# A graph network with a feed-forward block on one core: each layer projects before it sums

## The chip, the core and the metric

The program runs on one core of a Trainium2 chip. Its time is the device time of one execution in microseconds (us). The profile is one execution recorded by the hardware profiler. TensorE is PE there (PEld are its weight loads), VectorE is DVE, ScalarE is ACT, GpSimd is POOL, and SyncE, which here only issues transfers, is SP.

## What is computed

x has 50000 rows of 256 features; src and dst hold 12500 pairs drawn at random and are used here as a graph (the reference concatenates both directions and self loops to 75000 edges).

```python
def _gcn_conv(x, W, b, row, col, val, n):
    h = x @ W
    msg = val[:, None] * h[col]
    out = jax.ops.segment_sum(msg, row, num_segments=n)
    return out + b
...
for W, b in ((W0, b0), (W1, b1), (W2, b2)):
    val = _gcn_norm(row, col, n)
    x = jax.nn.relu(_gcn_conv(x, W, b, row, col, val, n))
...
x = x + gnn(layernorm(x))
x = x + ffn(layernorm(x)[None])[0]
```

val is a product of one factor per row and one per column, so it splits into dinv (row) and cinv (column). The feed-forward block computes logits of 8 heads with 64 slices from the normalised rows, a softmax over the slices of each head (slice weights, 512 a row), sums of the normalised rows by slice weight (tokens), attention among the 64 tokens of each head, and gives every row its mix of the results.

## The kernel before

Rows are worked on in 391 tiles of 128. Each engine has its own instruction stream; they meet only through semaphores, and every wait is written by hand. The helper `steps` (line 61) writes each stream as a loop with a prologue and an epilogue, and `at(t, d, op)` (line 79) issues the operation op for tile t+d in iteration t. So the order of the calls inside a loop is the order of the engine, and the offsets say how far ahead of the others a step runs. A semaphore wait holds back everything behind it on its engine, transfers included.

The stages are: loading and preparing weights; ranking the edges (one-hot products on TensorE); the column degrees; `layer_norm_pass` (line 867), which normalises x, scales it by cinv and writes a table of rows to memory, in 98 groups of four tiles with four buffers (SyncE loads, ScalarE's queue stores, line 958); three times `general_pass`, which does nothing on this data, and `layer` (line 1082); `slices` (line 1505), the attention among tokens; `spread_back` (line 1634).

`layer` sums first and projects then. For each tile the own rows come by an ordinary load (line 1174) and the rows of the other ends of edges by an indirect gather that GpSimd issues (line 1248). TensorE transposes the scaled own rows and adds the gathered rows, distributed by a one-hot matrix `pick` (lines 1278 and 1282), ScalarE copies the sums out of PSUM (1461), TensorE multiplies them by the layer's weights (1297), VectorE scales by dinv and adds the bias (`with_bias`, 1356), ScalarE applies relu and cinv (1469), and SyncE stores (1185). The last layer (`fused`) goes on: residual, statistics and normalisation on VectorE with the square root on GpSimd, transposes, logits as three split products, bias addition (1407), maximum (1412), eight exponentials with row sums on ScalarE (1486), division (1426), the token products (1322), and a running sum of the slice weights on GpSimd (1231). Its weights and its sums are split into a high and a low part in the same way (1393).

What sets the order in the last layer is this list on VectorE, and ones like it on the other engines:

```python
for t in steps(dve, -5, NT + 1, B, end=NT, behind=1, ahead=5):
    at(t, 2, with_bias)
    at(t, 0, add_bias)
    at(t, 0, maximum)
    ...
    at(t, -1, invert_sums)
    at(t, 5, pick_others)
    at(t, 4, sums_low)
    at(t, -1, divide)
    at(t, 2, normalise)
```

## Time and profile before

| | |
|---|---|
| runs, us | 5658.33, 5665.74, 5677.99 (median 5665.74) |
| profiled execution, us | 5662.2 |
| its span, first to last instruction, us | 5660.4 |
| PE busy | 4941.6 us (87%) |
| PEld busy | 3923.9 us (69%) |
| DVE busy | 4554.1 us (80%) |
| ACT busy | 3036.3 us (54%) |
| POOL busy | 3182.6 us (56%) |
| moved by transfers | 875.93 MB, mean 155 GB/s |
| granted TensorE clock, mean | 0.957 of 2.4 GHz |

The shares are averages over stages that differ much: the same engine is idle in one and full in the next. "Idle before" in a row is time in which the engine stood still just ahead of an instruction, with the instruction or transfer that released it. Durations of neighbours on one engine overlap a little, so the time from one start to the next is what counts in a dense stretch.

### The profile page before, as it was taken

The numbers are of one execution on the slowest core, as the hardware profiler recorded it, in microseconds if no ns is written. First come the engines' busy times: TensorE is split into PE (matmuls) and PEld (weight loads), VectorE is DVE, ScalarE is ACT, GpSimd is POOL, SyncE is SP. The second block draws the span as 40 slices with busy tenths as digits, with TensorE's granted clock in tenths as the row PEclk, the third lists the DMA queues.
The fourth block names the chain that finished last, engine by engine and source line by source line (L and its number), as shares of the span: only waits on it lengthen the run. The fifth ranks groups of instructions, "written<-read, shape, count | busy, mean of one in ns | idle before, by whom it ended". The sixth has DMA issues, their size and how long they took to land. (4 is left out here: it accounts for less than half of the span.)

```text
span 5660.4 us, 153854 instructions
## 1 busy us (share of the span) xinstructions
PE 4941.6 (87%) x30148; PEld 3923.9 (69%) x30148; DVE 4554.1 (80%) x13641; ACT 3036.3 (54%) x10957; POOL 3182.6 (56%) x5235
## 2 busy tenths in 40 slices
PE   5999977760069998999989999999999999799999
PEld 2444432220058887888878888888888888599999
DVE  5999986659966665666679999999999999577777
ACT  3777753330034444444458887778777777333333
POOL 3666658874466665666657776667666766200000
PEclk9999989995589999999999999999999999799999
DMA  0000002219966665767744444444444444288888
GB/s 26 0 0 0 0 18 59 60 45 326 332 207 204 202 204 175 206 203 203 204 152 155 154 154 139 142 138 152 138 138 138 144 139 138 85 285 287 285 286 270
DMA packets 787874, 875.93 MB, mean 155 GB/s; under 512 B 102664, under 2 KB 655649, under 8 KB 787828
## 3 DMA queue, kind: packets, MB, share of 16 engines
q1 hardware_dynamic: 679908, 747.01, 41.6%
q0 software_dynamic: 56304, 77.18, 5.5%
q10 hardware_dynamic: 51616, 51.26, 2.6%
q8 instruction: 14, 0.23, 0.0%
q14 instruction: 32, 0.26, 0.0%
HBM read 592.86 MB, written 358.90 MB: 168 GB/s over the span
## 5 line engine op out<-in xcount | busy, mean ns | idle before, releaser
L1248 POOL DMA_INDIRECT others<-features,row x1173 | 1213.4, 1034 | 775.9 <-POOL row L1238 483.7
L1486 ACT ACTIVATE ex<-lg,nmx 128x64 f32<-128x64 f32 x3128 | 1039.2, 336 | 1.4 <-DVE nmx L1412 1.4
L1278 PE MATMUL ps_sum<-ident,scaled_own 128*128 128x128 f32 x2346 | 656.9, 280 | 378.7 <-DVE scaled_own L1163 361.6
L1282 PE MATMUL ps_sum<-pick,others 128*128 128x128 f32 x4692 | 857.0, 278 | 10.7 <-DMA others<-features,row 10.7
L1356 DVE SCALAR_TENSOR_TENSOR z<-ps_out,dinv,gb_sb 128x256 f32<-128x256 f32 x1173 | 564.6, 481 | 369.9 <-PE ps_out L1297 360.0
L1297 PE MATMUL ps_out<-gw_sb,sumT_all 128*128 128x256 f32 x3128 | 806.3, 380 | 0.0
L1282 PEld LDWEIGHTS ps_sum<-pick,others 128*128 128x128 f32 x4692 | 722.4, 194 | 35.6 <-DMA others<-features,row 11.6
L1469 ACT ACTIVATE y<-z,cinv 128x256 f32<-128x256 f32 x782 | 397.3, 508 | 649.3 <-DVE z L1356 643.1
L1322 PE MATMUL ps_tok<-xn,w 128*128 128x256 f32 x3128 | 739.3, 379 | 1.5 <-DVE w L1426 1.5
L1278 PEld LDWEIGHTS ps_sum<-ident,scaled_own 128*128 128x128 f32 x2346 | 333.0, 142 | 510.6 <-DVE scaled_own L1163 449.2
L1322 PEld LDWEIGHTS ps_tok<-xn,w 128*128 128x128 f32 x3128 | 591.4, 190 | 95.9 <-DVE w L1426 2.3
L1486 ACT ACTIVATION_READ_ACCUMULATOR ex<-lg,nmx 128x1 f32 x3128 | 594.0, 190 | 0.0
L1231 POOL TENSOR_TENSOR weight_sum<-weight_sum,w 128x512 f32<-128x512 f32 x391 | 526.1, 1345 | 89.8 <-DVE w L1426 89.8
L1297 PEld LDWEIGHTS ps_out<-gw_sb,sumT_all 128*128 128x128 f32 x3128 | 536.0, 191 | 41.0 <-ACT sumT_all L1461 0.5
L1732 ACT ACTIVATE o_wT_high<-o_psT 128x512 fp32r<-128x512 f32 x391 | 233.5, 597 | 505.1 <-PE o_psT L1709 505.1
L1461 ACT ACTIVATE sumT_all<-ps_sum 128x256 f32<-128x256 f32 x782 | 286.0, 366 | 358.6 <-PE ps_sum L1282 358.1
L971 PE MATMUL o_ps<-mix_high,o_wT_high 128*128 128x256 f32 x1564 | 470.7, 301 | 0.0
L447 ACT ACTIVATE other_hot<-tile_hot,other 128x391 f16<-128x391 f16 x588 | 365.8, 622 | 175.9 <-DVE tile_hot L538 175.9
L972 PE MATMUL o_ps<-mix_low,o_wT_high 128*128 128x256 f32 x1564 | 437.4, 280 | 0.0
L973 PE MATMUL o_ps<-mix_high,o_wT_low 128*128 128x256 f32 x1564 | 437.0, 279 | 0.0
L1744 DVE TENSOR_TENSOR o_wT_low<-o_psT,o_wT_high 128x512 fp32r<-128x512 f32 x391 | 270.4, 692 | 194.1 <-ACT o_wT_high L1732 194.1
L426 POOL TENSOR_SCALAR lane_hot<-iota,lane_col 128x128 f16<-128x128 f32 x588 | 353.7, 602 | 119.2 <-POOL lane_col L424 119.2
(266 smaller groups left out, 12709.5 us busy)
## 6 DMA issues: line engine op xcount, KB each, us to landing
own<-features SPq DMA_DIRECT2D x1173, 128.0 KB
features<-y SPq DMA_DIRECT2D x782, 128.0 KB
slice_weights<-w SPq DMA_DIRECT2D x391, 256.0 KB, 2.1
o_w<-slice_weights SPq DMA_DIRECT2D x195, 512.0 KB
x_rows<-y SPq DMA_DIRECT2D x391, 128.0 KB
xres<-in_x SPq DMA_DIRECT2D x390, 128.0 KB
o_x<-x_rows SPq DMA_DIRECT2D x195, 256.0 KB
out<-o_o SPq DMA_DIRECT2D x195, 256.0 KB
```

What stands on the lines that cost most here:

```text
L971: nc.tensor.matmul(out, high, right[0], start=start, stop=False)
L972: nc.tensor.matmul(out, high, right[1], start=False, stop=False)
L973: return nc.tensor.matmul(out, low, right[0], start=False, stop=stop)
L1231: nc.gpsimd.tensor_tensor(ws[0:n, :], ws[0:n, :], w[0:n, t.slot(B), :], ALU.add).then_inc(wsum_done, 1)
L1248: nc.gpsimd.indirect_dma_start(out=others[b][:], out_offset=None, in_=source[0:NT * P, :], in_offset=bass.IndirectOffsetOnAxis(ap=row[:, r ...
L1278: nc.tensor.matmul(ps_sum[b][:, part], scaled_own[:, q, part], ident[:], is_transpose=True, start=True, stop=False)
L1282: last = nc.tensor.matmul(ps_sum[b][:, part], others[o][:, part], pick[:, q, :], start=False, stop=True)
L1297: last = nc.tensor.matmul(ps_out[b], turned_sums[0], k["w"][:, f, :], start=first, stop=final)
L1322: last = nc.tensor.matmul(ps_tok[i // 2][:, i % 2, :], w[0:n, t.slot(B), i * P:(i + 1) * P], xn[0:n, t.slot(B), :], start=first and i % 2 ...
L1356: V.scalar_tensor_tensor(z[:, b, :], ps_out[b], dinv[:, bass.ds(t.n, 1)], k["b"], ALU.mult, ALU.add).then_inc(z_done, 1)
L1469: nc.scalar.activation(y[:, q, :], z[:, b, :], ACT.Relu, scale=k["cinv"][:, bass.ds(t.n, 1)]).then_inc(y_done, 1)
L1486: nc.scalar.activation(ex[:, b, part], lg[:, b, part], ACT.Exp, bias=nmx[:, b, h:h + 1], accum_out=tot[:, b, h:h + 1]).then_inc(exp_done, 1)
```

## The change

Each graph layer is computed in the reference's order: rows are projected first and summed then. The first projection moves into the LayerNorm pass, now `project_first` (line 901 of the new file): its rows are transposed in pairs of tiles, multiplied by the first layer's weights, scaled by cinv and stored. `graph_layer` (1195) sums projected rows, adds the bias inside ScalarE's relu (the sums are transposed, so the bias is one value a partition), and multiplies by the next layer's weights. dinv moves into `pick` and into a table `own_scale`, both made once. `last_layer` (1350) only sums: the bias enters as a product of two parts through TensorE, the own rows are added by VectorE; the bias of the logits enters in the same way, and maximum and exponentials read the logits in PSUM, now in two banks. The token products have weights and rows exchanged, two products of 512 columns in place of four of 256, so `slices` needs no transposes. The order of each engine's list is new, too.

```diff
+                    for parts, whole, n in ((gb_parts, gb_sb, D), (blog_parts, blog, INNER)):
+                        ch.link(nc.vector.tensor_copy(high_part[:, 0:n], whole[:]))
...
+                    def keep_values(g):
+                        dve.wait_ge(value_made, g.n + 1)
...
+                    ch.link(V.tensor_tensor(own_scale[:], selfs[:], dinv[:], ALU.mult))
+                    ch.link(V.tensor_tensor(scratch[:], dinv[:], slot_dinv[:], ALU.subtract))
...
-        layer_norm_pass(nc, x, tables[0], NT, LAST, D, minus_half, eps, cinv, sb, sem)
+        project_first(nc, x, tables[0], dict(NT=NT, LAST=LAST, D=D, FC=FC, minus_half=minus_half, ident=ident,
+                                             w=gw_sb[:, 0, :, :], cinv=cinv), sb, ps, sem)
...
+                def load(t):
                     b = t.slot(B)
                     if t.reused(B):
-                        sp.wait_ge(y_done, t.plus(1 - B).n)
+                        sp.wait_ge(xn_done, t.plus(1 - B).n)
...
+                def store(t):
+                    b = t.slot(B)
+                    sp.wait_ge(y_done, t.n * PAIRS + PAIRS)
...
+                for t in steps(sp, 1 - B, NG, B, end=NG, ahead=B - 1):
+                    at(t, B - 1, load)
+                    at(t, 0, store)
...
-                for t in steps(dve, -1, NG + 1, B, end=NG, behind=1, ahead=1):
+                for t in steps(dve, -1, NG, B, end=NG, ahead=1):
                     at(t, 1, statistics)
                     at(t, 1, aggregate)
                     at(t, 0, normalise)
...
+                for t in steps(pe, -1, NG, B, end=NG, ahead=1):
+                    for p in range(PAIRS):
+                        at(t, 1, lambda u: turn(u, p))
+                        at(t, 0, lambda u: project(u, p))
...
-                for t in steps(act, 0, NG, B):
-                    b = t.slot(B)
-                    act.wait_ge(y_done, t.n + 1)
...
+                for t in steps(act, -1, NG, B, end=NG, ahead=1):
+                    for p in range(PAIRS):
+                        at(t, 1, lambda u: copy_turned(u, p))
+                        at(t, 0, lambda u: scale_out(u, p))
...
+                def relu(t):
...
+                        last = nc.scalar.activation(hT[:, b, part], ps_sum[b][:, part], ACT.Relu,
+                                                    bias=k["bT"][:, f:f + 1])
...
+                    V.tensor_scalar(y[:, q, :], ps_out[b], k["cinv"][:, bass.ds(t.n, 1)], None,
+                                    ALU.mult).then_inc(y_done, 1)
...
+                    for t in steps(pool, -10, NT + 1, RING, end=NT, behind=1, ahead=10, buffers=RING):
+                        at(t, 3, deviation)
+                        at(t, 10, gather)
+                        at(t, -1, add_weights)
...
+                    nc.tensor.matmul(ps_sum[b], k["bias_pick"][:], k["gb_parts"][:], start=True, stop=False)
...
+                    nc.tensor.matmul(ps_sum[b], pick[:, q, :], others[o][:], start=False, stop=True).then_inc(sums, 1)
...
+                    nc.tensor.matmul(ps_log[b], k["bias_pick"][:], k["blog_parts"][:], start=True, stop=False)
...
+                        last = nc.tensor.matmul(ps_tok[f], xn[0:n, q, f * P:(f + 1) * P], w[0:n, q, :],
+                                                start=first, stop=final, skip_group_check=True)
...
+                for t in steps(pe, -4, NT + 1, G, end=NT, behind=1, ahead=4, buffers=G):
+                    at(t, 1, turn)
+                    at(t, 4, aggregate)
+                    at(t, -1, tokens)
+                    at(t, 1, logits)
...
+                for t in steps(dve, -5, NT, B, end=NT, ahead=5):
+                    at(t, 0, maximum)
+                    at(t, 1, turned_low)
+                    at(t, 2, normalise)
+                    at(t, 3, add_own)
+                    at(t, 5, pick_others)
+                    at(t, 3, residual)
+                    at(t, 3, statistics)
+                    at(t, 3, mean_and_variance)
+                    at(t, 0, invert_sums)
+                    at(t, 0, divide)
```

Three places of the order of instructions matter below. The first is SyncE's queue in the first pass over x. Before, it holds loads only (the stores are on ScalarE's queue); 128x4x256 is one group, and the rows between the branches are the loop:

```order
L893 UNCONDITIONAL_BRANCH
L901 DMA ln_x<-in_x 128x4x256 x4
L72 UNCONDITIONAL_BRANCH
L72 ISA
L901 ISA
L901 DMA ln_x<-in_x 128x4x256
```

Now the same queue reads:

```order
L941 UNCONDITIONAL_BRANCH
L950 DMA ln_x<-in_x 128x4x256 x4
L960 DMA features<-ln_y 128x4x256
L950 DMA ln_x<-in_x 128x4x256
L960 DMA features<-ln_y 128x4x256
```

Four loads go ahead; from then on each load stands behind the store of the group four before it.

The second is TensorE in the same stage, which had no instruction there before. psT holds transposes and ps_out projected rows; 0 and 1 are the first and the second pair of tiles of a group:

```order
L1023 MATMUL ln_psT0_4<-ident,ln_xn_4 128x128 x4
L1023 MATMUL ln_psT1_4<-ident,ln_xn_4 128x128 x4
L1023 MATMUL ln_psT0_4<-ident,ln_xn_4 128x128 x4
L1033 MATMUL ln_ps_out0_4<-gw_sb,ln_xnT_4 128x256 x4
L1023 MATMUL ln_psT1_4<-ident,ln_xn_4 128x128 x4
L1033 MATMUL ln_ps_out1_4<-gw_sb,ln_xnT_4 128x256 x4
```

The first two rows turn group 0; from the third on, each pair of the next group is turned ahead of the projection of the same pair of this group.

The third is VectorE in the last layer, one iteration. Before (z is the sum with bias, lg the logits with bias, nmx the maxima, rtot the inverse sums of the exponentials):

```order
L1385 TENSOR_SCALAR xn<-y,mv,rstd 128x256
L1356 SCALAR_TENSOR_TENSOR z<-ps_out_0_10,dinv,gb_sb 128x256
L1407 TENSOR_TENSOR lg<-ps_log,blog 128x512
L1412 TENSOR_REDUCE nmx<-lg 128x8
L1369 SCALAR_TENSOR_TENSOR y<-z,xres 128x256
L1374 BN_STATS stats<-y 128x6
L1400 TENSOR_TENSOR xnT_low<-ps_T,xnT_high 128x256
L1378 BN_AGGR mv<-stats 128x2
L1417 RECIPROCAL rtot<-tot 128x8
L1348 TENSOR_SCALAR pick<-iota,slot_node 128x128
L1393 TENSOR_TENSOR sumT_low<-ps_sum_0_10,sumT_high 128x256
L1426 TENSOR_TENSOR w<-ex,rtot 128x512
```

Now:

```order
L1592 TENSOR_REDUCE nmx<-ps_log_10 128x8
L1587 TENSOR_TENSOR xnT_low<-ps_T_10,xnT_high 128x256
L1579 TENSOR_SCALAR xn<-y,mv,rstd 128x256
L1550 SCALAR_TENSOR_TENSOR z<-own,own_scale,ps_sum_10 128x256
L1543 TENSOR_SCALAR pick<-iota,slot_node,slot_dinv 128x128
L1563 SCALAR_TENSOR_TENSOR y<-z,xres 128x256
L1568 BN_STATS stats<-y 128x6
L1572 BN_AGGR mv<-stats 128x2
L1597 RECIPROCAL rtot<-tot 128x8
L1606 TENSOR_TENSOR w<-ex,rtot 128x512
```

Two operations are gone, and rtot and w, which belonged to the tile before that of nmx, now belong to the same tile.

## Rows read from the trace of the kernel before

**Rows 1.** Busy time of each engine by stretch: degrees, LayerNorm pass, last layer.
```profile
core 0: us, PE busy (x) PEld busy (x) DVE busy (x) ACT busy (x) POOL busy (x), PEclk, DMA share, GB/s
...
817.00:1269.00 452.00, 330.58 (x790) 127.63 (x790) 275.65 (x1198) 157.97 (x394) 349.06 (x782) 0.97 0.21 57
1269.00:1590.00 321.00, 0.00 (x0) 0.00 (x0) 290.41 (x1173) 0.00 (x0) 152.86 (x296) 0.50 0.98 319
...
2889.00:4880.00 1991.00, 1880.22 (x10948) 1648.13 (x10948) 1857.26 (x4692) 1492.63 (x7430) 1373.20 (x1959) 0.99 0.45 142
```

**Rows 2.** Timeline of the LayerNorm pass (start us, us, engine): first load, then a steady group.
```profile
1272.94 15.36 SPq L901 DMA_DIRECT2D ln_x<-in_x  x7
1276.39 1.41 DVE L928 BATCH_NORM_STATS2 ln_stats<-ln_x 128x6 f32<-128x256 f32 x4 [8.06 <-DMA ln_x<-in_x]
...
1375.53 1.40 DVE L928 BATCH_NORM_STATS2 ln_stats<-ln_x 128x6 f32<-128x256 f32 x4
...
1377.38 1.35 DVE L944 TENSOR_SCALAR ln_y<-ln_x,ln_mv,ln_scale 128x256 f32<-128x256 f32 x4
```

**Rows 3.** Timeline of TensorE in the first graph layer.
```profile
1801.66 0.27 PE L1278 MATMUL ps_sum<-ident,scaled_own 128*128 128x128 f32 x1
...
1802.33 1.03 PE L1297 MATMUL ps_out<-gw_sb,sumT_all 128*128 128x256 f32 x4
1803.19 0.27 PE L1278 MATMUL ps_sum<-ident,scaled_own 128*128 128x128 f32 x1
```

**Rows 4.** Costliest groups of the page: busy us, mean ns of one, idle before.
```profile
L1469 ACT ACTIVATE y<-z,cinv 128x256 f32<-128x256 f32 x782 | 397.3, 508 | 649.3 <-DVE z L1356 643.1
...
L1732 ACT ACTIVATE o_wT_high<-o_psT 128x512 fp32r<-128x512 f32 x391 | 233.5, 597 | 505.1 <-PE o_psT L1709 505.1
```

**Rows 5.** Timelines of SyncE's queue and VectorE in the first graph layer.
```profile
1801.73 0.35 SPq L1185 DMA_DIRECT2D features<-y  x1
1802.35 0.34 SPq L1174 DMA_DIRECT2D own<-features  x1
...
1806.15 0.35 DVE L1163 TENSOR_SCALAR scaled_own<-own,selfs 128x256 f32<-128x256 f32 x1 [0.44 <-DMA own<-features]
```

**Rows 6.** Busy time by stretch (columns as in rows 1): end of the last layer; first graph layer's start.
```profile
4857.82:4859.76 1.94, 0.01 (x2) 0.01 (x1) 1.87 (x7) 1.52 (x8) 0.00 (x0) 1.00 0.00 0
...
4860.30:4863.70 3.40, 3.40 (x9) 2.69 (x8) 2.92 (x4) 1.08 (x7) 1.96 (x2) 0.50 0.31 116
...
1600.44:1603.98 3.54, 3.54 (x14) 3.35 (x15) 0.00 (x0) 0.77 (x2) 2.35 (x4) 0.50 0.21 54
```

**Rows 7.** Timeline of VectorE in the last layer.
```profile
4001.76 0.68 DVE L1407 TENSOR_TENSOR lg<-ps_log,blog 128x512 f32<-128x512 f32 x1
4002.47 0.69 DVE L1412 TENSOR_REDUCE nmx<-lg 128x8 f32<-128x512 f32 x1
...
4004.57 0.42 DVE L1393 TENSOR_TENSOR sumT_low<-ps_sum,sumT_high 128x256 fp32r<-128x256 f32 x1
...
4006.22 0.68 DVE L1407 TENSOR_TENSOR lg<-ps_log,blog 128x512 f32<-128x512 f32 x1
```

**Rows 8.** Timeline of TensorE in the last layer, the token products of two tiles.
```profile
4005.80 1.89 PE L1322 MATMUL ps_tok<-xn,w 128*128 128x256 f32 x8
...
4010.49 0.81 PE L1322 MATMUL ps_tok<-xn,w 128*128 128x256 f32 x3
```

**Rows 9.** Timeline of VectorE at the end of the last layer, the last tile.
```profile
4868.31 0.69 DVE L1412 TENSOR_REDUCE nmx<-lg 128x8 f32<-128x512 f32 x1
...
4872.06 0.69 DVE L1426 TENSOR_TENSOR w<-ex,rtot 128x512 f32<-128x512 f32 x1
```

**Rows 10.** Timelines of VectorE and GpSimd in the last layer.
```profile
4000.08 1.37 DVE L1385 TENSOR_SCALAR xn<-y,mv,rstd 128x256 f32<-128x256 f32 x1 [0.47 <-POOL rstd L1224]
...
4000.02 1.26 POOL L1231 TENSOR_TENSOR weight_sum<-weight_sum,w 128x512 f32<-128x512 f32 x1
...
4002.37 1.09 POOL L1248 DMA_INDIRECT others<-features,row  x1 [0.89 <-POOL row L1238]
...
4004.78 0.57 POOL L1224 TENSOR_TENSOR rstd<-ve,minus_half 128x1 f32<-128x1 f32 x1
```

More of the change, by code:

```diff
@@ L280, in _ @@
                         sp.dma_start(to, frm).then_inc(loaded, 16)
-                    with nc.allow_non_contiguous_dma("one small vector, once"):
+                    with nc.allow_non_contiguous_dma("small vectors, once"):
+                        for l in range(LAYERS):
+                            sp.dma_start(gbT[:, l, :], gb[l].rearrange("(f p) -> p f", p=P)).then_inc(loaded, 16)
                         sp.dma_start(bx_sb[:], b_x.rearrange("(h c) -> c h", c=C)).then_inc(loaded, 16)
@@ L1095, in layer @@
         pick = sb("pick", [P, B, P], c=c)
-        sumT = [sb(f"sumT_{part}", [P, 2, D], FP32R if fused else FP32, c)
-                for part in (("high", "low") if fused else ("all",))]
-        z = sb("z", [P, 2, D], c=c)
+        hT = sb("hT", [P, 2, D], c=c)
         y = sb("y", [P, B, D], c=c)
@@ new lines, in last_layer @@
+def last_layer(nc, k, sb, ps, sem):
+    NT, D, FC, H, C, IC, INNER, LAST = (k[n] for n in ("NT", "D", "FC", "H", "C", "IC", "INNER", "LAST"))
+    ident, iota, token_sum = k["ident"], k["iota"], k["token_sum"]
+    B, G = BUFFERS, AHEAD
+    with Phase(nc) as c:
+        own = sb("own", [P, B, D], c=c)
+        others = [sb(f"others{i}", [P, D], c=c) for i in range(G)]
+        row = sb("row", [P, RING], I32, c)
+        pick = sb("pick", [P, B, P], c=c)
+        z = sb("z", [P, 2, D], c=c)
+        y = sb("y", [P, B, D], c=c)
+        xres = sb("xres", [P, B, D], c=c)
+        xn = sb("xn", [P, B, D], c=c)
+        stats = sb("stats", [P, 2, 6], c=c)
+        mv = sb("mv", [P, 2, 2], c=c)
+        ve = sb("ve", [P, 2, 1], c=c)
+        rstd = sb("rstd", [P, 2, 1], c=c)
+        xnT = [sb(f"xnT_{part}", [P, 2, D], FP32R, c) for part in ("high", "low")]
+        nmx = sb("nmx", [P, 2, H], c=c)
+        ex = sb("ex", [P, 2, INNER], c=c)
+        tot = sb("tot", [P, 2, H], c=c)
+        rtot = sb("rtot", [P, 2, H], c=c)
+        w = sb("w", [P, B, INNER], c=c)
+        ps_sum = [ps(f"ps_sum_{i}", [P, D], c=c) for i in range(2)]
+        ps_T = [ps(f"ps_T{i}", [P, D], c=c) for i in range(2)]
+        ps_log = [ps(f"ps_log{i}", [P, INNER], c=c) for i in range(2)]
+        ps_tok = [ps(f"ps_tok{i}", [P, INNER], c=c) for i in range(FC)]
+        cleared = sem("cleared", c)
+        own_in = [sem(f"own_in{i}", c) for i in range(B)]
+        others_in = [sem(f"others_in{i}", c) for i in range(G)]
+        x_in = [sem(f"x_in{i}", c) for i in range(B)]
+        y_out = [sem(f"y_out{i}", c) for i in range(B)]
+        w_out = [sem(f"w_out{i}", c) for i in range(B)]
+        row_made = sem("row_made", c)
+        picks = sem("picks_made", c)
+        sums = sem("sums_done", c)
@@ L1325, in tokens @@
                     last.then_inc(tokens_done, 1)
-                if fused:
-                    for t in steps(pe, -4, NT + 1, B, end=NT, behind=1, ahead=4):
-                        at(t, 1, turn)
-                        at(t, 4, aggregate)
-                        at(t, 3, project)
-                        at(t, 1, logits)
-                        at(t, -1, tokens)
-                else:
-                    for t in steps(pe, -1, NT, G, end=NT, ahead=1, buffers=G):
-                        at(t, 1, aggregate)
-                        at(t, 0, project)
+                for t in steps(pe, -4, NT + 1, G, end=NT, behind=1, ahead=4, buffers=G):
[3 more added lines that the diff above has]
+                    at(t, 1, logits)
@@ L1454, in _ @@
+                for f in range(FC):
+                    last = V.tensor_copy(token_sum[:, f, :], ps_tok[f])
+                last.then_inc(saved, 1)
+                dve.wait_ge(saved, 1)
             @block.scalar
             def _(act):
[L1456 to L1461 removed]
```

592 lines of the change are left out of this document (313 added, 279 removed).

## The prediction

> **What bounds the kernel now.** I read the busy time by stage first, then the timelines of single engines inside each stage. [rows 1] show, of the span of 5660.4 us, the degree phase, the LayerNorm pass (321 us) and the last layer (1991 us); the two graph layers lie between, and the setup, the slice phase and the closing pass fill the rest and hardly change. The reader should see a different limit in each. The LayerNorm pass moves 319 GB/s at a DMA share of 0.98 with TensorE idle, and VectorE is nearly full too; 98 groups of four tiles, less the start, take 3.1 us each. In a graph layer TensorE is dense: two transposes and two products of 128 columns (six passes of one length) take 0.67 us and the projection 0.86 us, 1.53 us a tile [rows 3]. In the last layer VectorE and TensorE are both nearly full, at 1991/391, about 5.0 us a tile.
>
> **First pass.** The new pass adds TensorE and ScalarE work, and moves the stores from ScalarE's queue to SyncE's. By work alone it is TensorE-bound: two transposes at 0.11 us (a sixth of 0.67) and two float32 products at 0.43 (half of 0.86) make 1.08 a tile, 4.32 a group [rows 3], against 3.1 now. ScalarE needs about 2.6 a group: two copies of 512 columns at 0.60 and four scalings at no more than 0.51, less their overlap [rows 4].
>
> But the order of the queues closes a loop. On SyncE the load of group t+4 stands behind the store of group t, which waits for y of group t. On VectorE the normalising of t+1 stands behind the statistics of t+2. On TensorE the projection of t stands behind the turning of t+1. So y(t), the scaled output of group t, needs xn(t+1), which needs x(t+2), whose load was issued only after y(t-2). Round this loop, for two groups:
> - y(t-2) done to store issued 0.1, store to next load issued 0.6 [rows 5], load to landing 3.45 with empty queues [rows 2]. The store's 512 KB go ahead of the load's on the same queue; at 319 GB/s they take 1.6 us, of which 0.6 have passed: +1.0. Together 5.15. The ends: 4.15 if the store costs nothing, and 6.7 if the 3.75 that a load of 128 KB took under load [rows 5] is the base and the further 384 KB come at 319 GB/s.
> - statistics to the end of the normalising, 3.20 (1375.53 to 1377.38, then 1.35 to its end) [rows 2].
> - TensorE's whole iteration 4.32, and 0.17 for its last result [rows 3].
> - ScalarE: one copy and two scalings, about 1.5 [rows 4]; semaphores 0.1.
> Sum 14.4 us for two groups at full clock, where TensorE has work for 8.64. The first groups come close together, so the 5.8 us of idleness stay in one piece behind every second group. In the tail of the last layer TensorE idled for 1.94 us and the granted clock then fell to 0.5 (1.2 GHz); after a long rest it worked 3.54 us at 0.5 before the clock rose [rows 6]. So I let each pair begin at half clock: 3.5 us at half cost 1.8, and I take 2.0. A pair costs 16.4. The first y lands some 25 us into the stage (memory clearing, first load, first turning), 48 pairs follow, 787, and 9 for the second group of the last pair and the store: 821 us in place of 321, **+500**. The ends are 13.4 a pair, without clock loss (+355), and 17.95, with the long load (+575).
>
> **Graph layers.** Products on TensorE are the same in number and shape, only in the order sum, relu, project. The floor stays 1.53; the measured time is 1.61 (391 tiles in 629 us between first and last tile). Part of the difference is an own-row load that lands late: issued at 1802.35, waited for until 1806.15 [rows 5]. The new output scaling on VectorE frees the store, and the load queued behind it, without ScalarE's relu of 0.51 [rows 4] in between, so those waits should shrink: 1.55 a tile, **-45** for both layers. The two half-width relus take ScalarE about 0.7 of 1.53 and are covered by the other products queued on TensorE, which stand between a sum and its projection; without that cover they would add 0.3 a tile. Ends: -65 (all waits go) and +15.
>
> **Last layer.** VectorE loses the bias addition of the logits (0.71, start to next start) and the low part of the sums (0.42 long, 0.34 of it before the next one starts) [rows 7]: 4.46 an iteration becomes 3.41, plus 0.36 of waits between neighbours that used to have other work between them (y behind z, aggregate behind statistics, w behind the reciprocal), 3.77. TensorE loses the projection and two transposes and gains two bias products: its dense 4.69 [rows 8] becomes about 4.3. Joining the token products saves loads of weights, not columns. ScalarE loses two operations. What is late next is a chain: w(t) is now made in the iteration of its own maximum, so maximum, eight exponentials, reciprocal and w stand in a row. The drain of the old kernel shows that chain alone: maximum started at 4868.31, w at 4872.06, 3.75 us [rows 9]; with 0.60 of w until the next maximum, 4.35 a tile. That is the floor; the reader sees both engines just under it.
>
> On top comes GpSimd. xn, normally 0.41, took 1.37 when it met the addition to weight_sum, and ended just behind it [rows 10]. In the new order GpSimd does deviation, gather, weight_sum behind the aggregate of t+3. After the aggregate, deviation (0.4 to the start of rstd, 0.57 for it), an issue gap that I put at 0.3 and the gather (1.0) let weight_sum start about 2.3 us later [rows 10], so 0.9 to 1.6 us into the next iteration, where xn and pick stand. Once in four tiles the copy of the rows (0.89 idle behind it) pushes it out of the way. I count half to one microsecond of hold in two of four tiles, which a slack of 0.6 partly absorbs: 4.53 a tile against 5.01, **-188**. Ends: 4.35 (-258) and 4.85, where each tile is held (-63).
>
> No row shows y, which has two inputs in SBUF, meeting weight_sum. The Trainium skill, "VectorE: DVE Perf Modes", section "Two Vector instructions with no wait between them", says that the second SBUF input of a VectorE instruction goes through a read interface shared with GpSimd. By it y is held as well, and the layer would take some 50 us more (0.13 a tile); no run here shows it yet.
>
> **Small edits.** Setup gets one more load issue and five more short VectorE steps. The degree phase gets three operations of 391 columns at its end and 98 short copies on VectorE, which has room there, since GpSimd and TensorE work longer (349 and 331 us of 452 against 276) [rows 1]. The slice phase loses eight transposes with their two copies, and short vector steps. At some 0.7 us for each operation of 512 columns (the bias addition in rows 7 is one) the three places come to about +3, +2 and -6: -1 together, ends -10 and +10.
>
> **Sum.** +500 -45 -188 -1 = +266 on the span of 5660.4 gives 5926; the profiled execution took 1.8 more than its span and lies 3.5 below the median of 5665.7, so about **5932 us** is what the median should read; I say 5930. Differences under 0.3% (17 us) can't be told from none.
>
> **The rivals.**
> - *The loop binds, the clock stays up.* A pair costs 14.4, the pass 725 us: 5834. For it speaks the degree phase, where TensorE was busy for 331 of 452 us and the mean clock 0.97 [rows 1]; against it, that its pauses there are short, and that one pause of 1.94 us was enough for the fall.
> - *The clock stays at half in the pass.* TensorE's part of the loop doubles to 8.64, a pair costs 18.7: 6040. Against it: at half clock TensorE would be busy for 17.3 of 18.7, and such stretches ended with the clock's rise.
> - *The loop doesn't bind (faster).* If the loads ran ahead of the stores far enough, the pass would be TensorE-bound: 98 groups at 4.32 and a start, +125, and the whole kernel 5555. It decides at 8.6 us for two groups: the loop would have to be 5.8 us shorter than its parts. The old closing pass has the same order of load and store and runs dense, but no engine there waits for a later group's load before it stores an earlier group.
> - *The last layer gains nothing* because weight_sum holds VectorE in each tile, whatever the pass does: 5930+188 = 6118.
>
> **How the numbers follow.** Forecast 0.55, clock up 0.20, clock at half 0.05, loop not binding 0.13, last layer without gain 0.04, others 0.03. The forecast's own range, from the ends of the load time and the last layer, is 5840 to 6040; with the warm case it becomes 5780 to 6060, which leaves out the faster case and the far ends. The faster case, with a little for others, gives faster 0.14; nothing lands near zero but by chance, 0.02; slower 0.84.
>
> **What would show it.** Right: in the first pass SyncE's loads issued in step with the stores, VectorE idle for "DMA ln_x", about 8.2 us a group, pauses of 5 to 6 us on TensorE in every second group, and a granted clock between 0.5 and 1 in the stage. Graph layers at 1.55 a tile. Last layer near 4.5 a tile, VectorE waiting for the last exponential, xn or pick at 1.3 us in some tiles. Wrong: TensorE dense at 4.3 us a group, or a wait on VectorE in the last layer that is not ex.

## The result, and the profile after

The changed kernel took 6332.75 us (median of 4 runs, 6330.31 to 6335.76), the kernel before 5671.86 us on the same chip (4 runs, 5658.33 to 5680.65): a ratio of 1.128, 95% interval 1.118 to 1.139. The forecast of 5930 (5780 to 6060) had the sign right and missed the size by 400 us. On the chips of the later experiments single runs of the kernel before also came out shorter, down to 5551 us, so comparisons with it leave little to read below 2%. Each single edit below was run once; between the runs of one build of the new code the spread was at most 11 us.

The spans of the two profiled executions, 5660.4 and 6328.6 us, divide as follows. A stage runs from its first load or its first pick to that of the next; the last layer ends with the last token product, the closing pass begins with its first transpose.

| stage | before, us | after, us | difference | forecast |
|---|---|---|---|---|
| up to the first load of the pass | 1272.9 | 1276.7 | +3.8 | +5 |
| first pass | 317.1 | 838.3 | +521.2 | +500 |
| two graph layers | 1297.9 | 1292.0 | -5.9 | -45 |
| last layer | 1986.5 | 2126.4 | **+139.9** | **-188** |
| slices | 60.1 | 54.5 | -5.6 | -6 |
| closing pass | 725.9 | 740.7 | +14.8 | 0 |

The difference of the spans is 668.2 us; of the 402 us between it and the forecast's +266, 328 lie in the last layer. The busy time by stage of the changed kernel (first pass, two graph layers, last layer, closing pass; columns as in [rows 1]):

```profile
core 0: us, PE busy (x) PEld busy (x) DVE busy (x) ACT busy (x) POOL busy (x), PEclk, DMA share, GB/s
...
1276.70:2115.00 838.30, 547.57 (x2346) 459.36 (x2346) 300.24 (x1173) 259.47 (x587) 130.90 (x197) 0.80 0.40 122
2115.00:2760.90 645.90, 621.13 (x3910) 531.34 (x3910) 422.80 (x1174) 244.64 (x782) 414.94 (x497) 0.99 0.69 199
2760.90:3407.00 646.10, 622.13 (x3910) 530.89 (x3911) 425.93 (x1173) 244.58 (x782) 414.54 (x497) 0.99 0.69 199
3407.00:5533.40 2126.40, 1741.48 (x6256) 1057.52 (x6256) 1982.47 (x3910) 1118.06 (x6648) 1399.82 (x1672) 0.99 0.41 133
...
5587.90:6328.60 740.70, 736.36 (x6256) 735.76 (x6256) 531.38 (x1173) 233.43 (x391) 0.00 (x0) 0.99 0.85 276
```

The first pass, which moved 319 GB/s, now moves 122, with no engine full: something waits in a circle. In the last layer VectorE is busy for 1982 of 2126 us, 93%, although it lost two operations a tile; it was busy for 1857 of 1991 before. Its busy time went up because single instructions became longer, as the page's costliest groups say at once:

```profile
L1579 DVE TENSOR_SCALAR xn<-y,mv,rstd 128x256 f32<-128x256 f32 x391 | 517.5, 1324 | 8.4 <-POOL rstd L1458 8.4
L1465 POOL TENSOR_TENSOR weight_sum<-weight_sum,w 128x512 f32<-128x512 f32 x391 | 506.6, 1296 | 18.9 <-DVE w L1606 6.7
```

An xn takes 0.40 us when nothing disturbs it; here its mean is 1.32. An instruction is called held below when it lasts far longer than usual and ends just behind a GpSimd instruction. The timeline of VectorE and GpSimd shows how:

```profile
4402.78 0.40 DVE L1579 TENSOR_SCALAR xn<-y,mv,rstd 128x256 f32<-128x256 f32 x1
4402.85 1.06 POOL L1474 DMA_INDIRECT others<-features,row  x1 [0.25 <-issue]
...
4403.49 1.85 DVE L1543 TENSOR_SCALAR pick<-iota,slot_node,slot_dinv 128x128 f32<-128x128 f32 x1
4403.95 1.30 POOL L1465 TENSOR_TENSOR weight_sum<-weight_sum,w 128x512 f32<-128x512 f32 x1
...
4408.11 1.05 POOL L1474 DMA_INDIRECT others<-features,row  x1 [0.18 <-issue]
4408.34 2.31 DVE L1579 TENSOR_SCALAR xn<-y,mv,rstd 128x256 f32<-128x256 f32 x1
4409.19 1.29 POOL L1465 TENSOR_TENSOR weight_sum<-weight_sum,w 128x512 f32<-128x512 f32 x1
```

In the first tile xn starts just ahead of the gather and gets through; pick starts during the gather and ends 0.09 us behind the addition to weight_sum. In the second, xn starts 0.23 us into the gather and ends 0.17 us behind the addition, 2.31 us long. Counted over the layer: of 391 tiles, xn was about 2.3 us long in 187 and pick about 1.85 in 95. Once in four tiles the copy of the rows pushed the addition further back, where it met neither; there w, the last operation of the tile, took 1.05 us in place of 0.69, in 95 tiles. No such row was in the trace of before, where xn was held in 113 tiles, and for no more than 1.37 us [rows 10].

The loop of the first pass, on SyncE's queue and VectorE (a store, a load, the statistics that wait for a load, and again):

```profile
1603.10 0.39 SPq L960 DMA_DIRECT2D features<-ln_y  x1
1603.76 0.38 SPq L950 DMA_DIRECT2D ln_x<-in_x  x1
...
1607.49 0.39 SPq L960 DMA_DIRECT2D features<-ln_y  x1
1608.16 0.38 SPq L950 DMA_DIRECT2D ln_x<-in_x  x1
1608.36 1.41 DVE L990 BATCH_NORM_STATS2 ln_stats<-ln_x 128x6 f32<-128x256 f32 x4 [9.56 <-DMA ln_x<-in_x]
...
1612.65 1.41 DVE L990 BATCH_NORM_STATS2 ln_stats<-ln_x 128x6 f32<-128x256 f32 x4 [1.09 <-DMA ln_x<-in_x]
```

VectorE stands 9.56 us for a load, then works off two groups close together. The load issued at 1603.76 is what the statistics of 1608.36 wait for, 4.6 us with its store ahead of it (the sum had 4.45 from its issue: 3.45 and 1.0). The next pair begins 17.0 us later. Over the pass the first transposes of a group run from 1285.5 to 2102.9, 97 intervals of 8.43 us: 16.9 a pair, where the forecast had 16.4. TensorE's clock follows the pauses, in the four stretches of two pairs:

```profile
1600.00:1608.20 8.20, 5.89 (x32) 4.85 (x30) 0.00 (x0) 4.44 (x11) 0.00 (x0) 1.00 0.44 128
1608.20:1616.40 8.20, 4.71 (x14) 3.89 (x15) 6.13 (x24) 0.08 (x1) 2.67 (x4) 0.60 0.40 128
1616.40:1624.60 8.20, 6.58 (x36) 5.52 (x34) 0.00 (x0) 5.22 (x12) 0.00 (x0) 0.99 0.37 122
1624.60:1632.80 8.20, 3.86 (x12) 3.38 (x13) 5.99 (x24) 0.00 (x0) 2.28 (x4) 0.64 0.44 134
```

Each pair begins at 1.2 GHz and ends at 2.4: read in steps of one microsecond, the granted clock here is 0.50 from 1611 to 1616 and 1.00 from 1617 to the pair's end. TensorE's pause ahead of each pair is 5.4 to 6.3 us long.

### The profile page after: what moved, and what is told of

Its sections match the earlier page's. It is cut to its first block and busy times, and to the rows that moved or that the text cites. A ratio compares the mean times of both kernels' runs of the same rounds, so it can differ in the third digit from the quotient of the medians.

```text
span 6328.6 us, 143330 instructions
## 1 busy us (share of the span) xinstructions
PE 5359.0 (85%) x27786; PEld 3809.3 (60%) x27786; DVE 4721.5 (75%) x12962; ACT 2797.9 (44%) x10762; POOL 3185.6 (50%) x4846
## 5 line engine op out<-in xcount | busy, mean ns | idle before, releaser
L1641 ACT ACTIVATE ex<-ps_log,nmx 128x64 f32<-128x64 f32 x3128 | 931.6, 324 | 664.3 <-DVE nmx L1592 664.3
L1525 PE MATMUL ps_tok<-w,xn 128*128 128x512 f32 x1564 | 776.9, 619 | 364.9 <-DVE w L1606 359.8
L1343 ACT ACTIVATE hT<-ps_sum,gbT 128x128 f32<-128x128 f32 x1564 | 489.2, 364 | 803.4 <-PE ps_sum L1283 797.8
L1293 PE MATMUL ps_out<-gw_sb,hT 128*128 128x256 f32 x3128 | 806.1, 380 | 0.0
L1641 ACT ACTIVATION_READ_ACCUMULATOR ex<-ps_log,nmx 128x1 f32 x3128 | 678.4, 217 | 0.0
L1326 DVE TENSOR_SCALAR y<-ps_out,cinv 128x256 f32<-128x256 f32 x782 | 378.5, 484 | 391.8 <-PE ps_out L1293 386.1
L1283 PE MATMUL ps_sum<-pick,others 128*128 128x128 f32 x3128 | 568.5, 277 | 9.3 <-DMA others<-features,row 9.2
L1293 PEld LDWEIGHTS ps_out<-gw_sb,hT 128*128 128x128 f32 x3128 | 535.9, 191 | 40.7 <-ACT hT L1343 0.5
L1579 DVE TENSOR_SCALAR xn<-y,mv,rstd 128x256 f32<-128x256 f32 x391 | 517.5, 1324 | 8.4 <-POOL rstd L1458 8.4
L1033 PE MATMUL ln_ps_out<-gw_sb,ln_xnT 128*128 128x256 f32 x1564 | 452.6, 442 | 0.0
```

The source lines that it names most:

```text
L1033: last = nc.tensor.matmul(ps_out[p][:, j, :], xnT[:, p, j, f * P:(f + 1) * P], k["w"][:, f, :], start=(f == 0), stop=(f == FC - 1))
L1283: last = nc.tensor.matmul(ps_sum[b][:, part], others[o][:, part], pick[:, q, :], start=False, stop=True)
L1293: last = nc.tensor.matmul(ps_out[b], hT[:, b, f * P:(f + 1) * P], k["w"][:, f, :], start=(f == 0), stop=(f == FC - 1))
L1343: last = nc.scalar.activation(hT[:, b, part], ps_sum[b][:, part], ACT.Relu, bias=k["bT"][:, f:f + 1])
L1525: last = nc.tensor.matmul(ps_tok[f], xn[0:n, q, f * P:(f + 1) * P], w[0:n, q, :], start=first, stop=final, skip_group_check=True)
L1579: V.tensor_scalar(xn[:, q, :], y[:, q, :], mv[:, b, 0:1], rstd[:, b, :], ALU.subtract, ALU.mult).then_inc(xn_done, 1)
```

## The experiments

**The last layer: who holds VectorE.** Three accounts were set against each other: S, the addition to weight_sum holds xn and pick, from the moment it is next in GpSimd's order; G, the gather holds them by itself; C, a chain from maximum to w sets the pace and the holds fill idle time. The first three runs change only the addition.

```diff
 # l1: the addition ahead of the gather
                         at(t, 3, deviation)
-                        at(t, 10, gather)
                         at(t, -1, add_weights)
+                        at(t, 10, gather)
```

> The changed kernel with one edit: in the last layer GpSimd adds w to weight_sum before it issues the gather, no longer behind it. Theory S (the addition to weight_sum holds xn and pick on VectorE from the moment it is next in GpSimd's order, also while the gather ahead of it still runs; the gather by itself holds nothing for long): the addition now starts about 1.1 us behind the aggregate and ends 2.4 us behind it, just about when xn comes up; xn up to 0.7 us, pick 0.34, last layer about 4.5 us a tile (1760 us instead of 2145), total about 5950. Theory G (the gather holds VectorE by itself): xn or pick, now beside the gather, 1.2 us or more in most tiles; about 4.9 a tile, total about 6130. Theory C (not GpSimd but the row maximum, exponentials, reciprocal, w sets the pace, the holds fill idle time): 5.4 a tile, total unchanged at 6330.

Measured: 6009.8 us, the last layer 1810 us, 4.55 a tile. Pick is 0.33 us in all tiles, also where it starts beside the gather. But the addition met xn in nearly every tile:

```profile
3999.72 1.26 POOL L1465 TENSOR_TENSOR weight_sum<-weight_sum,w 128x512 f32<-128x512 f32 x1
4000.15 0.98 DVE L1579 TENSOR_SCALAR xn<-y,mv,rstd 128x256 f32<-128x256 f32 x1
4001.15 1.05 POOL L1474 DMA_INDIRECT others<-features,row  x1 [0.17 <-issue]
4001.45 0.33 DVE L1543 TENSOR_SCALAR pick<-iota,slot_node,slot_dinv 128x128 f32<-128x128 f32 x1
```

xn's 1.0 us is more than the 0.7 that S gave, and the total is 60 us more; the tile is as S had it (4.5). C is out; so is G for pick, which started inside a gather in 285 tiles.

```diff
 # l2: the addition left out
                         at(t, 10, gather)
-                        at(t, -1, add_weights)
...
                         dve.wait_ge(w_out[q], t.uses(B) * 16)
-                        dve.wait_ge(wsum_done, t.plus(1 - B).n + 1)
```

> The changed kernel without the addition of w to weight_sum in the last layer (the normaliser of the tokens is left out; everything else runs). S: xn 0.4 and pick 0.35 everywhere, the chain from maximum to w is what is left, 4.35 to 4.45 a tile, last layer about 1715 us, total about 5900. G: xn still near 1.2 us in half the tiles, pick in a quarter; 4.8 to 4.9 a tile, total about 6110. C: unchanged, 5.4 a tile, 6330.

Measured: 5844.9 us; xn and pick are 0.40 and 0.37 us on average. xn started inside a gather in 281 tiles and took at most 0.42 in them, pick at most 0.48, so a gather with no addition behind it holds neither. The last layer took

```profile
3402.60:5051.20 1648.60, 1629.06 (x6256) 1051.04 (x6256) 1464.87 (x3910) 1121.57 (x6648) 787.45 (x1281) 0.99 0.52 171
```

1649 us, 4.15 a tile. That is shorter than the 4.35 that the prediction called the floor: TensorE, busy for 1629 of 1649 us, is what is left, and the chain of maximum, exponentials, reciprocal and w is no longer than that.

```diff
 # l3: the addition first, behind pick of the same iteration
                     pool.wait_ge(wsum_done, t.n + 1)
+                    pool.wait_ge(picks, t.n + 7 if t.g is not None else min(t.at + 7, NT))
...
+                        at(t, -1, add_weights)
                         at(t, 3, deviation)
                         at(t, 10, gather)
-                        at(t, -1, add_weights)
```

> The changed kernel with the addition to weight_sum put first in GpSimd's iteration and made to wait until pick of the same iteration is done, so that it runs beside y, the statistics, the aggregate and the reciprocal. S: xn 0.4 and pick 0.35 in all tiles, w perhaps 1.05 where it meets the end of the addition; about 4.45 a tile, total about 5920. G: xn beside the gather 1.2 us or more, 4.9 a tile or longer, total 6110 or more. C: 5.4 a tile, 6330.

Measured: 5893.9 us, the last layer 1692 us, 4.26 a tile in the steady part. Nothing is left out here. VectorE and GpSimd (lines of this kernel are one higher):

```profile
4001.04 1.05 POOL L1475 DMA_INDIRECT others<-features,row  x1 [0.19 <-issue]
...
4001.28 0.40 DVE L1580 TENSOR_SCALAR xn<-y,mv,rstd 128x256 f32<-128x256 f32 x1
...
4002.51 1.30 POOL L1466 TENSOR_TENSOR weight_sum<-weight_sum,w 128x512 f32<-128x512 f32 x1 [0.42 <-DVE pick L1544]
```

xn starts 0.24 us into the gather, as in the changed kernel, and takes 0.40 instead of 2.31. The difference is that the addition behind the gather still has a wait to meet. What is still held is w, where it begins beside the addition (1.05 us or more in 96 tiles); over the layer w takes 43 us more than in l2, and the whole layer is 44 us longer. The statistics, the aggregate and the reciprocal, which also have their operands in SBUF only, are not held: the statistics began while the addition ran in 287 tiles, the other two in 377, and all kept their usual 0.43, 0.18 and 0.20 us. Two more runs put such a wait ahead of the addition in the changed kernel's own order, against what is left of G, that the gather holds xn where xn starts in its first part (G' in the expectations). The first was set one tile too early (`t.n + 4` where the second has `t.n + 5`):

> The changed kernel with GpSimd's order kept (deviation, gather, addition to weight_sum), and only a wait for xn of the same iteration put ahead of the addition, so that it stands behind the gather but can't be next for VectorE's xn. Theory S: xn 0.40 us in all tiles though it still meets the gather; the addition starts within 0.6 us of xn's end, and pick, behind z, now waits for the rest of it alone, 1.1 to 1.4 us long, in nearly all tiles: 4.9 to 5.1 a tile, total 6140 to 6220. Theory G' (xn is held by the gather when it starts in its first part, whatever follows): xn 1.2 us or more in half of the tiles, and the tile longer than in the changed kernel, total above 6330.

Measured: 6327.7 us, with xn still 2.3 us in 187 tiles. By its numbers that is what G' gave, but the wait was for the xn of the tile before, which VectorE had already done when the gather ran, so it held nothing back and the run told nothing about G. The second is one tile later:

```diff
 # l7: GpSimd's order kept; the addition waits for the xn beside its gather
                     pool.wait_ge(wsum_done, t.n + 1)
+                    pool.wait_ge(xn_done, t.n + 5 if t.g is not None else min(t.at + 5, NT))
```

> As the run with the wait for xn, which was one tile too early and so already met (xn stayed at 2.3 us): now GpSimd's addition to weight_sum, still behind the gather, waits for the xn that VectorE does beside that gather. Theory S: xn 0.40 us in all tiles although it runs beside the gather; the hold moves to the next instructions that can be held, pick (1.1 to 1.9 us) or, where pick slips through, y (1.0 to 1.7), in most tiles; 4.9 to 5.4 a tile, total 6140 to 6330. Theory G' (the gather holds xn when xn starts in its first part, whatever follows): xn 1.2 us or more in half of the tiles.

Measured: 6198.5 us, 5.03 us a tile, as S had it.

```profile
4002.02 1.06 POOL L1475 DMA_INDIRECT others<-features,row  x1 [0.19 <-issue]
...
4002.26 0.40 DVE L1580 TENSOR_SCALAR xn<-y,mv,rstd 128x256 f32<-128x256 f32 x1
...
4002.97 1.53 DVE L1544 TENSOR_SCALAR pick<-iota,slot_node,slot_dinv 128x128 f32<-128x128 f32 x1
4003.10 1.30 POOL L1466 TENSOR_TENSOR weight_sum<-weight_sum,w 128x512 f32<-128x512 f32 x1
```

xn ran beside the gather in 189 tiles and took 0.40 in each; G is out. Pick, which starts when the addition's waits are met but the gather isn't over, lost to an addition that starts 0.13 us after it; it was held in 287 of 391 tiles. So the hold can begin before the addition starts, while the gather ahead of it still runs, if the addition's waits are met; where they are not, it doesn't.

It doesn't begin with the gather in every tile. Once in four tiles the gather itself starts late, behind the copy of the rows, and there the changed kernel shows

```profile
4398.95 1.08 POOL L1474 DMA_INDIRECT others<-features,row  x1 [0.89 <-POOL row L1189]
4399.31 0.42 DVE L1563 SCALAR_TENSOR_TENSOR y<-z,xres 128x256 f32<-128x256 f32 x1
4400.07 1.29 POOL L1465 TENSOR_TENSOR weight_sum<-weight_sum,w 128x512 f32<-128x512 f32 x1
```

The addition has no wait left to meet, yet y, 0.36 us into the gather, gets through in 95 tiles, and so does pick at 0.10 in 94. In l5 below, y starts 0.38 to 0.48 us into such a gather in 92 tiles and is held in all of them, for 2.2 us or more. At which moment of the gather the hold begins, and by what, is not shown.

**Is y held too?** The prediction named a rule that nothing had shown.

```diff
 # l5: l3, and pick ahead of z on VectorE
+                    at(t, 5, pick_others)
                     at(t, 3, add_own)
-                    at(t, 5, pick_others)
                     at(t, 3, residual)
```

> The kernel with the addition to weight_sum behind pick, and pick moved ahead of z on VectorE, so that the addition (1.3 us) is running when y starts. y reads two operands from SBUF. If such an instruction is held by the addition as xn is (the rule of the Trainium skill that the prediction named, VectorE: DVE Perf Modes, two Vector instructions with no wait between them): y takes 0.9 to 1.3 us instead of 0.41, the tile 4.3 to 4.6 us, total 5980 to 6090. If only xn and pick can be held: y 0.41, 4.1 a tile, total as with the addition behind pick in the old order, 5894.

Measured: 6275.9 us, 5.26 a tile, dearer than either account had it. The addition starts ahead of y:

```profile
4001.86 1.29 POOL L1466 TENSOR_TENSOR weight_sum<-weight_sum,w 128x512 f32<-128x512 f32 x1
4002.00 1.43 DVE L1564 SCALAR_TENSOR_TENSOR y<-z,xres 128x256 f32<-128x256 f32 x1
```

and the group of y over the layer:

```profile
L1564 DVE SCALAR_TENSOR_TENSOR y<-z,xres 128x256 f32<-128x256 f32 x391 | 629.4, 1610 | 13.4
```

y is 1.61 us on average in place of 0.41. z, which reads PSUM and one operand in SBUF, is not held: it stays at 0.47 in l5, and in the kernel before it began while the addition ran in 275 tiles and took at most 0.49. This agrees with the rule of the Trainium skill (VectorE: DVE Perf Modes, Two Vector instructions with no wait between them) that the second SBUF input is read through an interface shared with GpSimd. Here it costs 1.0 us a tile against l3, 382 us in all, where the prediction had named 50.

**The first pass: the loop.**

```diff
 # p1: stores on ScalarE's queue (the store itself unchanged, act in place of sp)
                     at(t, B - 1, load)
-                    at(t, 0, store)
...
                 for t in steps(act, -1, NG, B, end=NG, ahead=1):
                     for p in range(PAIRS):
                         at(t, 1, lambda u: copy_turned(u, p))
                         at(t, 0, lambda u: scale_out(u, p))
+                    at(t, 0, store)
```

> The changed kernel with the stores of the first pass issued by ScalarE again, behind the scaling of each group; the loads stay alone on SyncE. Loop theory (load of t+4 stuck behind the store of t): the loop is gone, TensorE sets the pace at 4.32 us a group, its clock at full speed, the pass takes about 450 us in place of 832, total about 5950. Rival (the clock or the store traffic, not the order, makes the pass slow): pairs stay near 17 us, or come down only to 14, total above 6170.

Measured: 5932.1 us, the pass about 445:

```profile
1276.00:1721.00 445.00, 426.43 (x2346) 375.50 (x2346) 300.50 (x1173) 259.97 (x587) 125.23 (x198) 0.98 0.70 230
```

TensorE is busy for 426 of 445 us. With the same loads and stores the traffic nearly doubled, from 122 to 230 GB/s, so the transfers as such were not the limit; and the clock came up by itself when the pauses went. A second run leaves the stores on SyncE and lengthens the loop instead.

```diff
 # p2: each store one group later
-                for t in steps(sp, 1 - B, NG, B, end=NG, ahead=B - 1):
+                for t in steps(sp, 1 - B, NG + 1, B, end=NG, behind=1, ahead=B - 1):
                     at(t, B - 1, load)
-                    at(t, 0, store)
+                    at(t, -1, store)
```

> The changed kernel with the stores of the first pass left on SyncE, but each issued one group later (behind the next load but one). Loop theory: the same loop of about 15 us at full clock (17.1 with what the clock costs) now covers three groups in place of two: 5.0 to 5.7 us a group, first pass 515 to 580 us instead of 832, TensorE idle once in three groups, total 6015 to 6080. Rival (loads and stores on one queue go one after the other, or SyncE's queue as such is the limit): the pass stays above 750 us, total above 6250.

Measured: 5980.9 us, the pass 490, a little under the range.

```profile
1276.00:1766.00 490.00, 439.90 (x2346) 371.12 (x2346) 300.14 (x1173) 259.48 (x587) 130.95 (x196) 0.98 0.67 209
```

TensorE in the timeline:

```profile
1511.36 0.66 PE L1023 MATMUL ln_psT<-ident,ln_xn 128*128 128x128 f32 x4 [1.16 <-DVE ln_xn L1006]
...
1525.85 0.32 PE L1023 MATMUL ln_psT<-ident,ln_xn 128*128 128x128 f32 x1 [0.87 <-DVE ln_xn L1006]
```

It pauses once in three groups, ahead of 1511.36 and 1525.85, and for 0.7 to 1.5 us only; its clock stays at 2.4 GHz (0.98 on average with the start). From 1282.8 to 1754.8 the 97 intervals are 4.87 us each, 14.6 for three groups. This is taken as the loop at full clock, which the prediction put at 14.4. By difference, the 16.9 of the changed kernel is 14.6 and 2.3 for the clock (2.0 in the prediction). TensorE's busy time agrees: 548 us against 440 here for the same products, 108 us over 48 pairs, 2.2 a pair.

**Both edits together.** l3 and p1 in one kernel, which leaves nothing out:

> The changed kernel with both edits together: stores of the first pass on ScalarE's queue, and the addition to weight_sum behind pick. They lie in different stages, so their gains should add: 6332.8 - 400.7 - 438.9 = 5493 us, 3.1% below the kernel before. If the two were not independent (the clock, for one, coming out of the first pass differently), 5530 or more.

Measured: 5498.2 us (4 runs, 5491.6 to 5502.1), as added up. Its ratio to the kernel before, counted against that one's shortest runs on that chip, is 0.986, interval 0.978 to 0.994; their medians stand at 5498 and 5682. A second measurement, on another chip:

> The kernel with both edits again, in more rounds: 5493 to 5502, and 0.967 of the kernel before's usual 5680; beside such runs of the kernel before as came at 5558 it is about 0.989.

Measured: 5497.6 us (6 runs, 5494.3 to 5498.6), ratio 0.983, interval 0.978 to 0.988; the 11 runs of the kernel before lay between 5551 and 5684. The version is shorter than every run of both kernels, but only by some 1 to 2% against the old kernel's shorter ones. Why the old one varies was not found.

```profile
1275.60:1719.90 444.30, 427.61 (x2346) 376.43 (x2346) 300.70 (x1173) 259.51 (x587) 122.74 (x196) 0.98 0.70 231
...
3013.10:4705.50 1692.40, 1663.85 (x6256) 1055.36 (x6256) 1509.08 (x3910) 1118.34 (x6648) 1343.53 (x1672) 0.99 0.51 167
```

Against the kernel before, the pass is 127 us longer and the last layer 294 us shorter.

**The old kernel's own hold.** Two attempts to move the addition in the kernel before failed.

```diff
 # b1: the addition of t-2 first, behind xn of the iteration before
                     pool.wait_ge(wsum_done, t.n + 1)
+                    pool.wait_ge(xn_done, t.n + 4 if t.g is not None else min(t.at + 4, NT))
...
-                        for t in steps(pool, -6, NT + 1, B, end=NT, behind=1, ahead=6):
+                        for t in steps(pool, -6, NT + 2, B, end=NT, behind=2, ahead=6):
+                            at(t, -2, add_weights)
                             at(t, 6, gather)
                             at(t, 2, deviation)
-                            at(t, -1, add_weights)
```

> The kernel before with the addition to weight_sum moved: one iteration later and first on GpSimd, behind a wait for xn of the iteration before, so that it runs beside z, the bias addition and the maximum, which read PSUM. Theory S: xn no longer 1.36 us in 113 of 391 tiles; TensorE's dense 4.69 us a tile is what is left, last layer about 1860 us instead of 1991, total about 5550. Rival (the holds lie off the path there, since TensorE sets the pace over four tiles): 5.0 a tile, total 5640 or more.

Measured: 5763.9 us. xn is 0.41 in all tiles, but it now waits for rstd, whose deviation stands behind the delayed gather:

```profile
4004.09 0.57 POOL L1224 TENSOR_TENSOR rstd<-ve,minus_half 128x1 f32<-128x1 f32 x1
4004.69 0.41 DVE L1386 TENSOR_SCALAR xn<-y,mv,rstd 128x256 f32<-128x256 f32 x1 [0.73 <-POOL rstd L1224]
```

One wait took the place of the other, 5.29 us a tile. The second puts the deviation ahead of the gather (order: addition, deviation, gather):

> The kernel before with the addition to weight_sum first in GpSimd's iteration behind a wait for xn of the iteration before, and now the deviation ahead of the gather, so that rstd isn't late. S: xn 0.41 in all tiles and no wait for rstd; TensorE's dense 4.69 to 4.8 a tile, last layer 1840 to 1880 us instead of 1991, total 5530 to 5570 (where two of the seven runs of the kernel before on this chip lay by themselves, 5558 and 5595). Rival (the holds are off the path, or the new order makes the gathers late): 5.0 or more a tile, total 5650 or more.

Measured: 5940.4 us, 5.7 a tile. Now the gather stands directly before the addition, and y starts there:

```profile
4000.42 1.09 POOL L1249 DMA_INDIRECT others<-features,row  x1 [0.89 <-POOL row L1239]
...
4001.44 1.68 DVE L1370 SCALAR_TENSOR_TENSOR y<-z,xres 128x256 f32<-128x256 f32 x1
4001.54 1.29 POOL L1232 TENSOR_TENSOR weight_sum<-weight_sum,w 128x512 f32<-128x512 f32 x1
```

In both runs xn was held nowhere, as meant, and both totals missed the forecast, by some 210 and 390 us, and lie where the rivals had them, though for other causes: a wait for rstd, and a held y. The third leaves the addition and its wait out, as l2 does:

> The kernel before without the addition to weight_sum (the normaliser of the tokens is left out). S: xn 0.41 in all tiles, 4.69 to 4.8 us a tile, last layer 1840 to 1880 us, total 5520 to 5560. Rival (the holds lie off the path in the old order): 5.0 a tile, total 5650 or more. Beside the changed kernel without the addition it tells what the change is worth to the last layer where nothing is held: 4.16 a tile there.

Measured: 5519.0 us; the last layer 1852 us, with TensorE busy for 1837. So the addition cost the old layer 134 us of its 1987: in the profiled run xn was held for 108 us (0.96 in 113 tiles) and waited for rstd for 60 us, 5 without the addition. Without it in either kernel, the change takes the layer from 1852 to 1649. The 134 belongs to an old run of 5662 us; whether the shorter ones, down to 5551, had fewer holds can't be said, as none was profiled.

## Why the prediction was wrong, point by point

- **First pass, +500.** Right in mechanism and nearly in size: +521. The loop at full clock is 14.6 us (14.4 forecast), the clock costs 2.3 (2.0). All the signs named in advance are there: loads in step with the stores, VectorE idle for ln_x, a granted clock between 0.5 and 1. TensorE's pauses were 5.4 to 6.3 us (5 to 6 forecast). Of the rivals, the clock that stays up came in p2, where the pauses were at most 1.5 us; the loop that doesn't bind is what p1 built, and the pass then took 445 us, 128 more than before, as that rival said (+125).
- **Last layer, -188: the step that failed.** "I count half to one microsecond of hold in two of four tiles, which a slack of 0.6 partly absorbs". Measured: 1.9 us in 187 of 391 tiles (xn) and 1.5 in 95 (pick). From the groups, xn was busy for 517.5 us where l2 has 158, and pick for 276 where 391 x 0.34 is 133: 503 us of hold, 1.29 a tile; w adds 35 (307.5 against 272.6 in l2). 1649 + 538 = 2187 against the 2126 measured, so a tenth of it was absorbed, where the forecast had about half. What was missed is that the hold reaches back through the gather. The prediction let the hold begin with the addition; in the trace of before the addition never stood directly behind a gather, so no row showed the longer hold. The rival "weight_sum holds VectorE in each tile" named the right instruction, but priced it at no gain, not at a loss of 140.
- **Its floor.** "That is the floor", 4.35 a tile, was too high: 4.15 in l2. The 3.75 us from maximum to w belonged to the old code, not to the chain as such: in l3 it takes 3.46 (maximum at 4000.35, w at 4003.81), and so it does in the changed kernel's own last tile. The exponentials, which now read PSUM, account for most of it: they keep ScalarE busy for 932 us in place of 1039, 0.28 a tile. TensorE's share, put at about 4.3, was the limit at 4.15. (The prediction also writes 1991/391 as about 5.0; it is 5.09, with the stage's start and end, while its sum goes by the pace from tile to tile, 5.01.) The gain without any hold, 1852 to 1649 or 204 us, is near the 188 forecast, but that is luck: the 134 us that the addition cost the old kernel, which the sum did not set apart, and the higher floor pulled opposite ways. The sign named for this layer, VectorE waiting for the last exponential, did not come: the reciprocals waited 7 us for it in all.
- **y and the rule of the Trainium skill.** It was given no part in the sum, for want of a row. In the changed kernel y never starts beside the addition (0.41 to 0.43 in all tiles), so leaving it out was right there; l5 and b2 show what it costs where they meet.
- **Graph layers, -45.** Measured -6, inside the range given for the term (-65 to +15). The own-row loads did stop being late (VectorE's wait for them fell from 58 us to 7 in a stretch of some 670 tiles of either kernel), but TensorE's wait for scaled_own went only from 24.9 to 21.5 us. The tile stayed at 1.60 to 1.61 us (1.55 forecast), so the distance from 1.53 wasn't made of those waits.
- **Closing pass, 0.** +14.8 us with unchanged code: TensorE is dense in both kernels, and the products took 304, 281 and 283 ns instead of 301, 280 and 279. Every run with the new code shows 737 to 742, every one with the old 725 to 726. The cause is open; no experiment was made on it.

## What to carry to other kernels

When GpSimd and VectorE both work from SBUF, list GpSimd's order and ask what stands behind what: a tensor operation whose waits are met can hold VectorE already while the gather ahead of it runs. Held here were xn and pick (tensor_scalar from SBUF to SBUF) and y and w (two inputs in SBUF); not held were the instructions with an input in PSUM, and the statistics, aggregate and reciprocal. Give the operation a wait on the last instruction that could be held, and put it beside work that can't be; then look again at who waits for what it has delayed. And follow each queue round in a circle: a load behind a store of an earlier group makes a loop as long as all the engines between them, and its length divided by the groups it spans is the pace, unless an engine has more work than that.

## What was not expected of the hardware

- An instruction on VectorE was held by a GpSimd instruction that, by the trace, had not started: xn began at 4408.34, the addition at 4409.19, and xn ended behind the addition, at 4410.65. The Trainium skill, SBUF — State Buffer, section "Who interferes with whom", says of GpSimd and a VectorE instruction in a 2-port mode that whoever issues first gets the shared pair of ports for the whole instruction. By the starts in the trace that would have been xn (that xn runs in such a mode is not shown here); l3 and l7 show that the hold needs the addition's waits to be met, and not that it has started.
- A gather alone does little to VectorE: 0.40 us for xn in 281 tiles of l2 and 189 of l7, up to 0.6 for the short operations of the graph layers beside it.
- The operation w, with its two operands in SBUF, took 1.05 us or more in place of 0.69 in the 95 tiles of the changed kernel in which it began while the addition was running, while the aggregate and the reciprocal, in SBUF only as well, kept their 0.18 and 0.20 in 94.
- Three orders that differ only in where a 1.3 us addition of GpSimd stands (the changed kernel, l1, l3) differ by 6333, 6010 and 5894 us.
